# Attention maxima pass: pieces issued in pairs, 64 rows of contraction each, on the two halves of TensorE's rows

**Profile.** How to read it: one execution, slowest core, us unless ns; L and a number is a source line. 1 busy time by engine, 2 the same in 40 slices (tenths; PEclk the granted TensorE clock), 3 DMA queues, 4 the chain that set the end, 5 groups by cost and what they waited for, 6 DMA issues and landing times. The chain is left out here.

```text
span 2827.1 us, 50169 instructions
## 1 busy us (share of the span) xinstructions
PE 2674.2 (95%) x19664; PEld 1466.0 (52%) x19664; DVE 2098.9 (74%) x3526; ACT 1805.1 (64%) x2466; POOL 632.9 (22%) x415
## 2 busy tenths in 40 slices
PE   3999999979999999889979999999999999999996
PEld 1544444458888888755534444444444444444442
DVE  6975666667778877556657887888778787888886
ACT  3713433369999999942247667676777667676753
POOL 0100000058888888821120000000000000000005
PEclk9999999999999999999989999999999999999998
DMA  4443322221212212222211111111111111111125
GB/s 148 116 167 111 99 68 74 72 80 32 54 50 54 54 32 54 73 76 89 90 53 53 45 53 53 53 46 53 52 53 52 53 46 53 53 53 46 52 67 201
DMA packets 83762, 196.66 MB, mean 70 GB/s; under 512 B 13264, under 2 KB 17744, under 8 KB 83280
## 3 DMA queue, kind: packets, MB, share of 16 engines
q1 hardware_dynamic: 83536, 193.58, 23.3%
HBM read 157.81 MB, written 35.72 MB: 68 GB/s over the span
## 5 line engine op out<-in xcount | busy, mean ns | idle before, releaser
L494 ACT ACTIVATE shared<-shared,offsets 128x512 f32<-128x512 f32 x992 | 658.9, 713 | 85.4 <-DVE shared L523 46.0
L1040 POOL TENSOR_TENSOR shared<-shared 128x1024 f16<-128x1024 f32 (+1 forms) x256 | 522.8, 2069 | 115.8 <-ACT shared L1175 107.0
L1623 PE MATMUL yp<-wo_ahead,shared 128*128 128x512 f16 x2016 | 451.0, 381 | 22.8 <-DVE region L1738 16.9
L1602 PE MATMUL gp<-region,ring 128*128 128x512 f16 x2112 | 461.5, 380 | 4.6 <-DVEq L1730 3.1
L329 DVE TENSOR_REDUCE maxima<-sx 128x1 f32<-128x512 f32 (+3 forms) x640 | 362.8, 603 | 94.7 <-PE sx L319 63.1
L1602 PE MATMUL gp<-region,head 128*128 128x512 f16 x1920 | 416.8, 379 | 0.0
L523 DVE TENSOR_TENSOR shared<-shared 128x512 f32<-128x512 f32 x496 | 341.1, 688 | 28.2 <-ACT shared L494 0.5
L1170 ACT ACTIVATE shared<-st,coef 128x1024 f16<-128x1024 f32 (+1 forms) x320 | 321.2, 1004 | 44.5 <-PE st L1103 38.2
L441 POOL TENSOR_TENSOR maxima<-maxima,eps 128x1 f32<-128x1 f32 x48 | 9.1, 189 | 1509.4 <-DVE maxima L1258 1432.6
L872 PE MATMUL pq<-region,ht 128*128 128x512 f16 x1536 | 338.1, 379 | 2.9 <-DVEq L926 2.9
L1602 PEld LDWEIGHTS gp<-region,ring 128*128 128x128 f16 x2112 | 207.1, 98 | 256.1 <-issue 6.8
(11 more groups left out here) (151 smaller groups left out, 3868.5 us busy)
## 6 DMA issues: line engine op xcount, KB each, us to landing
qk_pairs<-r_pair SPq DMA_DIRECT2D x128, 128.0 KB, 2.3
shared<-in_down_codes SPq DMA_DIRECT2D x42, 256.0 KB, 3.0
shared<-in_down_scales SPq DMA_DIRECT2D x84, 128.0 KB, 3.3
shared<-in_gate_codes SPq DMA_DIRECT2D x40, 256.0 KB, 3.1
shared<-in_gate_scales SPq DMA_DIRECT2D x80, 128.0 KB, 3.3
shared<-in_up_codes SPq DMA_DIRECT2D x40, 256.0 KB, 3.1
shared<-in_up_scales SPq DMA_DIRECT2D x80, 128.0 KB, 3.3
xt<-in_x SPq DMA_DIRECT2D x16, 512.0 KB, 5.5
```

Source lines behind the costliest of these rows:

```text
L494: a.activation(line[:, k % 4, :], code7, ACT.Identity, scale=slope, bias=offsets[:, k:k + 1]).then_inc(s_L.sem, 1)
L1040: eng.tensor_tensor(pt_pair[:, n0(u, g) % PT_RING, 1, 0:w], probs[:, n0(u, g) % P_RING, 0:w], pt_pair[:, n0(u, g) % PT_RING, 0, 0:w], ALU. ...
L1602: mm = pe.matmul(gp[:, e % 2, m, :], wgu[par][:, m, a, col0:col0 + P], xnT[:, b, k, tok], start=(k == 0 and a == b), stop=(k == KT - 1 and ...
L1623: mm = pe.matmul(yp[:, d % 4, :], inter[:, c % 2, a, t, j * P:(j + 1) * P], wd[:, b, t * E + n * CH:t * E + (n + 1) * CH], start=(t == 0 a ...
```

**Old kernel.**

| what | value |
|---|---|
| time, median of 3 | 2829.55 us (2829.29 to 2831.92) |
| the profiled execution: its own time, its span | 2828.93 us, 2827.1 us |
| PE busy | 2674.2 us (95%) |
| DVE busy | 2098.9 us (74%) |
| ACT busy | 1805.1 us (64%) |
| POOL busy | 632.9 us (22%) |
| 700 to 800 us, inside the attention stage | PE 96.02, DVE 79.32, ACT 91.70, POOL 82.91 of 100 us; granted clock 1.00 |
| 1150 to 1200 us, scores without maxima pieces | PE 43.51, DVE 20.21, ACT 47.48, POOL 43.49 of 50 us |

**Task.**

```python
h = layernorm(x)
q, k, v = h @ Wq, h @ Wk, h @ Wv                   # 16 heads of 64, q and k with rotary embedding
logits = einsum('bhqd,bhkd->bhqk', q, k)
logits = where(causal, logits, -1e9) / sqrt(64)
attn = softmax(logits)
x = x + layernorm(einsum('bhqk,bhkd->bhqd', attn, v) @ Wo)
# then x + layernorm(down(silu(gate(h2)) * up(h2))), h2 = layernorm(x), weights from NF4 codes and scales
```

**Patch.** The maxima of heads 1 to 15 are taken from the high parts of Q and K alone, with 64 rows of contraction. Two pieces are issued one after the other: the first with Q high and K high on partitions 0 to 63, the second with the copies on partitions 64 to 127, into the two banks of `sx`. The upper copy of Q high comes from one more 256 KB load per head into `copy_even` or `copy_odd`, which take the place of `wo_ahead`. The masks of both pieces, where there are any, follow the two matmuls. A slot has one pair ahead of the first half of its P times V work, and in slots with four pieces a second pair ahead of the second half; before, a slot's pieces were divided between the two. Heads 1 and 2, which had three or so per slot, now have four or two. Two of the Wo loads move from head 14 to head 15. Left out of the diff are hunks that only rename `wo_ahead` in the later stages.

```diff
--- before.py
+++ after.py
@@ -250,8 +250,8 @@
         n_lo = {kind: sum(k == kind for k in by_pool) for kind in (True, False)}
 
         RING = 3
-        FIRST_SLOTS = [4] + [3] * 12
-        SECOND_SLOTS = [3, 2, 2] * 5 + [3, 2]
+        FIRST_SLOTS = [4, 2] * 6 + [4]
+        SECOND_SLOTS = [4, 2, 2, 2, 2, 2] * 2 + [4, 2, 2, 2, 2]
         assert sum(FIRST_SLOTS) == sum(SECOND_SLOTS) == NI
         maxima_in, turn_in = {}, {}
         y = XLEAD + 2
@@ -263,6 +263,7 @@
                 k, y = k + n, y + 1
             turn_in[y] = head
         assert y == HEADS * NGH
+        assert all(len(todo) % 2 == 0 for todo in maxima_in.values())
         c23 = ctx.enter_context(ExitStack())
         head0 = sb("head0", [P, 4, S], F16, c23)
         xq, xk, q2, k2 = ([head0[:, n, :]] for n in range(4))
@@ -273,6 +274,7 @@
         rinv = maxima[:, 98:102].rearrange("p (u j) -> p u j", u=2)
         m16 = maxima[0:ST, P:2 * P].bitcast(F16).rearrange("p (u q) -> p u q", u=2)
         d_X = loads("d_X", RING, 3)
+        d_Q = loads("d_Q", 2)
         d_M = loads("d_M", 2, 3)
         d_ms = loads("d_ms", 2)
         s_guard = signal("s_guard")
@@ -296,6 +298,8 @@
             sp.dma_start(xq[r][:, :], both(0, head)).then_inc(d_X.sems[r], 16)
             for copy in range(2):
                 sp.dma_start(xk[r][copy * D:(copy + 1) * D, :], part_of(1, head, 0)).then_inc(d_X.sems[r], 16)
+            if head:
+                sp.dma_start(copies[head % 2][D:P, :], part_of(0, head, 0)).then_inc(d_Q.sems[head % 2], 16)
 
         def load_low(sp, head):
             u = head % 2
@@ -321,6 +325,27 @@
             if diagonal:
                 mm = pe.matmul(banks[:, b, w - P:w], ident_bf[:, :], mask_bf[:, :], start=False, stop=True)
             mm.then_inc(s_X.sem, 1)
+
+        def pair(pe, banks, head, k, ready):
+
+            masks = []
+            for n in range(2):
+                ready(head, k + n)
+                qt, c = items[k + n]
+                w = min(CH, (qt + 1) * P - c * CH)
+                b, r = (head % 2 * NX + k + n) % 2, head % RING
+                rows = slice(n * D, (n + 1) * D)
+                q = xq[r][rows, qt * P:(qt + 1) * P] if n == 0 else copies[head % 2][rows, qt * P:(qt + 1) * P]
+                diagonal = (qt + 1) * P - c * CH <= CH
+                mm = pe.matmul(banks[:, b, 0:w], q, xk[r][rows, c * CH:c * CH + w], start=True, stop=not diagonal)
+                if diagonal:
+                    masks.append(banks[:, b, w - P:w])
+                elif not masks:
+                    mm.then_inc(s_X.sem, 1)
+            for n, bank in enumerate(masks):
+                first_of_two = n == 0 and (len(masks) == 1) and (items[k][0] + 1) * P - items[k][1] * CH <= CH
+                pe.matmul(bank, ident_bf[:, :], mask_bf[:, :], start=False, stop=True
+                          ).then_inc(s_X.sem, 2 if first_of_two else 1)
 
         def maximum(v, banks, head, k):
             qt, c = items[k]
@@ -1010,16 +1035,18 @@
         q2.append(shared[:, 6, :])
         k2.append(shared[:, 7, :])
         assert P_RING == 2 and PT_RING == 4 and 2 * GROUP == S
+        copy_odd = sb("copy_odd", [P, S], F16)
         ring = sb("ring", [P, RING - 1, 2, S], F16)
         for r in range(RING - 1):
             xq.append(ring[:, r, 0, :])
             xk.append(ring[:, r, 1, :])
-        wo_ahead = sb("wo_ahead", [P, 2, S], F16)
-        wo_raw = [t.bitcast(F32) for t in (head0[:, 2, :], head0[:, 3, :], wo_ahead[:, 0, :], wo_ahead[:, 1, :],
+        copy_even = sb("copy_even", [P, S], F16)
+        copies = [copy_even, copy_odd]
+        wo_raw = [t.bitcast(F32) for t in (head0[:, 2, :], head0[:, 3, :], copy_even[:, :], copy_odd[:, :],
                                            ring[:, 0, 0, :], ring[:, 0, 1, :], ring[:, 1, 0, :], ring[:, 1, 1, :])]
         c3 = ctx.enter_context(ExitStack())
         assert RING == 3 and (HEADS - 3) % RING == 1 and (HEADS - 2) % RING == 2 and KT == 8
-        d_wo = loads("d_wo", 2, 4)
+        d_wo = loads("d_wo", 1, KT)
         wo_v = wo.rearrange("(k p) n -> p k n", p=P)
         st3 = ps("st3", [P, 2, GROUP], F32, c3)
         sx = ps("sx", [P, 2, CH], F32, c3)
@@ -1065,8 +1092,8 @@
                     else:
 
                         early = head == HEADS - 2
-                        for k in (2, 3, 4, 5) if early else (0, 1, 6, 7):
-                            sp.dma_start(wo_raw[k], wo_v[:, k, :]).then_inc(d_wo.sems[0 if early else 1], 16)
+                        for k in (4, 5) if early else (0, 1, 2, 3, 6, 7):
+                            sp.dma_start(wo_raw[k], wo_v[:, k, :]).then_inc(d_wo.sems[0], 16)
                     if head and head + 1 < HEADS:
                         load_low(sp, head + 1)
 
@@ -1107,14 +1134,14 @@
                         c0 += w
                     mm.then_inc(s_S.sem, 1)
 
-                def item(head, k):
+                def ready(head, k):
                     if k == 0:
                         pe.wait_ge(d_X.sems[head % RING], d_X.done(head // RING))
                     if k == 1:
+                        pe.wait_ge(d_Q.sems[head % 2], d_Q.done((head - 1) // 2))
                         pe.wait_ge(s_m.sem, s_m.room(head))
                     else:
                         pe.wait_ge(s_xr.sem, s_xr.room(head * NI + max(k - 1, 0)))
-                    piece(pe, sx, head, k)
 
                 def times_v(t, u, g, half):
                     m, first, last, pieces = groups3[g]
@@ -1149,10 +1176,9 @@
                     if y in turn_in:
                         turn_max(pe, sx, turn_in[y])
                     todo = maxima_in.get(y, [])
-                    first = (len(todo) + 1) // 2
                     for half in range(2):
-                        for head, k in todo[first:] if half else todo[:first]:
-                            item(head, k)
+                        for head, k in todo[half * 2:half * 2 + 1]:
+                            pair(pe, sx, head, k, ready)
                         if w:
                             times_v(*w, half)
                 pe.wait_ge(s_unset.sem, s_unset.done(1))
...
```

More of the change, by code:

```diff
@@ L1226, in build @@
         wgu_first = ring
-        xn = wo_ahead[:, :, :].bitcast(F32)
+        xn = [copy[:, :].bitcast(F32) for copy in copies]
         tp4 = ps("tp4", [P, KT, P], F32, c4)
@@ L1346, in step @@
                         for k in range(KT):
-                            mm = pe.transpose(tp5[:, k, :], xn[:, u, k * P:(k + 1) * P], ident[:, :])
+                            mm = pe.transpose(tp5[:, k, :], xn[u][:, k * P:(k + 1) * P], ident[:, :])
                         mm.then_inc(s_t5.sem, 1)
@@ L1357, in weights @@
                                      ).then_inc(s_wohi.sem, 1)
-                for n in range(2):
-                    a.wait_ge(d_wo.sems[n], d_wo.done(0))
+                a.wait_ge(d_wo.sems[0], d_wo.done(0))
                 def step(st):
@@ L1425, in step @@
                         v.wait_ge(s_t5.sem, s_t5.room(i))
-                        v.tensor_scalar(xn[:, u, :], xres[:, u, :], s2[:, 12:13], s2[:, 14:15], ALU.subtract,
+                        v.tensor_scalar(xn[u], xres[:, u, :], s2[:, 12:13], s2[:, 14:15], ALU.subtract,
                                         ALU.mult).then_inc(s_xn.sem, 1)
@@ L1445, in build @@
         inter = shared[:, 6:8, :].rearrange("p u (a t c) -> p u a t c", a=2, t=2)
-        wd = wo_ahead
+        wd = copies
         sg = sb("sg", [P, 2, CH], F32, c5)
@@ L1505, in unit_place @@
             if m == 0:
-                return 2, wd[:, 0, cols], wd[:, 1, cols], q
+                return 2, wd[0][:, cols], wd[1][:, cols], q
             return m - 1, wgu[1 - par][:, m - 1, 0, cols], wgu[1 - par][:, m - 1, 1, cols], q
@@ L1618, in down @@
                                             mm = pe.matmul(yp[:, d % 4, :], inter[:, c % 2, 0, 1, j * P:(j + 1) * P],
-                                                           wd[:, b, E + n * CH:E + (n + 1) * CH],
+                                                           wd[b][:, E + n * CH:E + (n + 1) * CH],
                                                            start=False, stop=(b == 1))
@@ L1623, in down @@
                                         mm = pe.matmul(yp[:, d % 4, :], inter[:, c % 2, a, t, j * P:(j + 1) * P],
-                                                       wd[:, b, t * E + n * CH:t * E + (n + 1) * CH],
+                                                       wd[b][:, t * E + n * CH:t * E + (n + 1) * CH],
                                                        start=(t == 0 and a == b), stop=(t == 1 and a == 1))
```

**Outcome.** The edit cost 0.74% of the run time.

The changed kernel takes 2852.15 us (2851.65 to 2853.09) against 2830.74 us (2829.29 to 2832.33) for the kernel before in the same comparison: ratio 1.0074, 95% interval 1.0062 to 1.0086, slower by 21.4 us. The forecast was 2840 us, slower, with 0.57 on slower.

What follows compares the result with a forecast made beforehand. ScalarE, with two exponentials per slot, and TensorE were both taken to have little slack in attention. Adding 20 us for late scores and a few for two heads, less 12 us, gave +11 us: 2840 us, range 2810 to 2858.

Steps and rivals of the forecast that it cites:

- little slack in this stage: Attention stage, 610 to 1195 us: ScalarE waits 32.5 us for scores, TensorE's maxima weight loads 31.8 us for a bank.
- Each of 300 pairs saves TensorE up to 0.21 us: Maxima pieces on TensorE: running two row halves at once saves at most 63 us, little where ScalarE runs back to back.
- 12 us are credited for scores that come earlier: Attention stage outside the blocked slots: earlier scores were set against the added time as a saving of 12 us.
- a second reduction on the path to the next scores: Slots with a low-half subtraction: +0.64 us less some 0.2 us, so +0.45 us; 3 places, 15 heads, +20 us.
- the chain: VectorE subtraction (1.64 us), two reductions (1.28 us together), both pieces and P times V halves, then scores; ScalarE idled 1.25 us.
- Two heads with fuller slots add a few: Two heads with four pieces in some slots: a few us more, no exact figure.
- The strongest way to the other side: Attention stage: TensorE's lead absorbs blocked slots, removing half or more of ScalarE's 32.5 us waits; about 2810 us; faster 0.31.

**Why the prediction was right on the direction and short on the size.**

The prediction said 2840 us, slower by about 11 us; the kernel took 2852.15 us against 2830.74 us, slower by 21.4 us. The direction held and the time lay in the stated range; one term of the sum was too large, and another, a saving, was in truth a cost.

The main cause, in two parts. First, the maxima pieces no longer fit TensorE for less: going from 128-row to 64-row matmuls and back costs it about 0.1 us each way, so a pair of 512 and 128 columns with its mask holds it 0.48 us where the two pieces held it 0.33 us, and all 600 pieces, undisturbed (where no wait for a bank adds to them), hold it 140 us instead of 124 us. Second, the order: a pair ahead of all the P times V work of its slot waits for two reductions with nothing to do meanwhile. Both were tried singly and together. In brackets is what each kernel took more than the kernel before in the same comparison (2830.74 us, and 2831.58 us for the upper right one), then the time of one head in its trace, as the mean of heads 2 to 13 (before: 39.21 us):

```
                       pair ahead of P times V         pair between its halves
pieces over 128 rows   2843.4 us (+12.6), 40.03 us     2834.2 us (+2.6), 39.19 us
pieces over 64 rows    2852.2 us (+21.4), 40.43 us     2837.3 us (+6.6), 39.38 us
```

The lower left kernel is the change. Read across, the place costs 10.0 us over 128 rows and 14.8 us over 64, or 0.84 and 1.05 us for a head. Read down, the 64 rows cost 8.8 us where the pair stands first and 4.0 us where it stands in the middle, or 0.40 and 0.19 us for a head. By the traces the two together cost a head more than singly; in the whole times the 4.8 us between these differences are no more than their intervals allow. That a slot which is already late has nothing to hide the switch behind would explain it, but no run shows that.

Point by point:

- TensorE and ScalarE both have little slack in this stage: right. The 16 us that the pieces take more when undisturbed and the 6 us that they wait longer make 22 us, and the kernel lost 21.4 us. Over the kernels with the pieces changed this goes on: the pieces with their waits hold TensorE 11 us more over 128 rows in pairs ahead of P times V (kernel +12.6 us), 6 us more over 64 rows in the middle (+6.6 us), 85 us more over 64 rows one by one (+82 us). It is no exact account: over 128 rows in the middle they hold it 4 us less, and the kernel took 2.6 us more.
- Each of 300 pairs saves TensorE up to 0.21 us, and 12 us are credited for scores that come earlier, a figure for which the prediction names no row: this step failed. It took the overlap, which is real (in the trace of the change two pieces of a pair both start at 913.16 us), for a saving, and left out what the 64-row matmuls cost their neighbours. With 64 rows alone, one by one in the old order, the kernel took 2912.6 us: 121 us of TensorE for 600 pieces, 0.2 us each. A pair shares that 0.2 us, and the shorter piece that it hides is worth 0.21 us at best and 0.05 us at 128 columns. The Trainium skill, "TensorEngine Tiling (Array Packing)", Key Properties, says of this: "Changing tiling mode (not just tile) drains the TensorE". The trace agrees in that time goes at each change of mode, with 0.20 us instead of 0.11 us from a 256-column matmul to the piece behind it and 0.32 us instead of 0.21 us from a 512-column piece to its follower.
- The pair puts a second reduction on the path to the next scores, about 0.45 us at three places per head, 20 us in all: the mechanism was right, the size too large. With 128 rows and the pair first, which is this term by itself, a head took 40.03 us instead of 39.21 us, 0.8 us and not 1.35 us, and the kernel 12.6 us more. Moved between the halves the pair cost a head nothing (39.19 us). ScalarE's waits moved less than the chain said: ahead of the first group of a head 1.25 us before and 1.50 us with the change.
- Two heads with fuller slots add a few: not seen in the times. These counts alone, in the old order, gave 2830.6 us, no change. With the whole change the first two heads took 6.6 us more, but with the switches, the order and a lower granted clock in them (0.71 from 580 to 600 us, against 0.96 before).
- The strongest way to the other side is a lead for TensorE from the time saved, 2810 us: there was no time saved to build a lead from, as the undisturbed pieces took 16 us more.

That the sum came as near as 10 us is in part luck. It had some 23 us for the order and the fuller slots, which together measured 12.6 us, and this excess of 10 us hid half of the error in the other term, a saving of 12 us that was in truth a cost of 9 us.

**What to carry to other kernels.**

Before packing short contractions into pairs, count the switches: a pair of 64-row matmuls between 128-row ones paid about 0.2 us here, and two 512-column pieces side by side only just earned it back (0.42 us against 0.43 us). It may pay where many 64-row matmuls follow each other or the whole stage is in 64 rows, which was not tried; in the kernel with single 64-row pieces, two that followed each other paid the switch once and not twice. When a unit of work is made larger so that it wants two buffers at once, put independent work ahead of it: half of the P times V work, put there, was worth 14.8 us. The time that a group of matmuls holds the engine is read from the start of the matmul before to the start of the one behind, not from its own durations.

**What the runs showed of the hardware.**

Two matmuls on different halves of the rows started 3 to 4 ns apart in 73 of the 90 pairs of two unmasked 512-column pieces; in the other 17 the second piece came 0.2 us or more behind the first. The Trainium skill, "TensorE: Matmul & The Clock Gate", Part 3, gives about 4 ns between such starts, and the trace agrees. The gap on each side of them was the surprise, and its median is even from run to run: from the end of the columns of the matmul before to the 64-row piece 96 to 98 ns, against 2 ns to a 128-row piece; from a 512-column 64-row piece to the next 128-row matmul 318 to 319 ns, against 216 ns from a 128-row piece and 226 ns from one 64-row piece to another. It was the same for one 64-row matmul as for two. From 600 us to the end of the maxima pieces the clock was granted in full (1.00, the 2.4 GHz level).
